# Bias strip built by shifted reads of an SBUF table instead of a DRAM copy, with the first slots reordered

## The edit

- The DRAM tensor and its store are gone. Sixteen DMAs, one for each head, read the negated table in SBUF: all 128 rows of head h come from partition h, with a step of one element, and go to the 128 partitions of the strip. Each group of four heads has a semaphore, and VectorE waits for a group when it comes to it. The table now lies in the storage of `y` and `yT`, so VectorE's first write of `y` waits for the last group.
- The bucket table is loaded on ScalarE's DMA queue, and TensorE runs 7 instead of 14 filler matmuls ahead of the table's matmul; later fillers go from 2 and 3 to 1.
- The copies of the turned normalised rows (`xnT`, `xnTr`) go from ScalarE to VectorE, `xn2` is scaled in part before q's bits, and ScalarE fills group 0's outer strip before it copies the centred rows. VectorE waits for those rows after slot 0's row maximum.
- k's path matmuls come inside slot 0, its leaves and numbers a slot later, and v's logits, leaves and numbers a slot later too.

```diff
@@ -140,7 +140,6 @@
         nbd = pT[:, 0, 2].rearrange("p t q -> p (t q)")
         nbq = pT[:, 0, 3].rearrange("p t q -> p (t q)")
         onehot_s = pt[0:BUCKETS, 0, 0:VARIED]
-        rel = pt[0:H, 1, 0:VARIED]
         att = sb("att", [P, QT, P])
         attT = sb("attT", [P, NQ])
         g1 = [sb(f"g1_{i}", [P, W1ROW]) for i in range(BUFS)]
@@ -150,8 +149,9 @@
         kT2 = sb("kT2", [P, NS])
         qT2 = sb("qT2", [P, NQ])
         v2 = sb("v2", [P, KT, P])
-        y = sb("y", [P, QT, P])
-        yT = sb("yT", [P, NQ])
+        late = sb("late", [P, 2 * NQ])
+        y, yT = late[:, 0:NQ].rearrange("p (t c) -> p t c", c=P), late[:, NQ:2 * NQ]
+        rel = late[0:H, 0:VARIED]
         den2 = sb("den2", [P, 3, QT])
 
         ps = ctx.enter_context(nc.psum_tensor("ps", [P, 8, NS], F32))
@@ -160,7 +160,7 @@
 
         TAB_B, NBQ_B, XC_B, XN_B, XR_B, XN2_B, ROWS_B = 1, 3, 6, 2, 3, 1, 5
         WARM_B = 7
-        LOGIT = {"k": ((2, 0), (3, 0)), "v": ((7, 0), (4, 0)), "f": ((5, 0), (6, 0))}
+        LOGIT = {"k": ((2, 0), (3, 0)), "v": ((7, 0), (6, 0)), "f": ((5, 0), (6, 0))}
         PATH = {"q": ((4, 0), (4, NQ)), "k": ((7, 0), (4, 0)), "v": ((7, 0), (6, 0)), "f": ((7, 0), (6, 0))}
         ID_B = {"q": 6, "k": 4, "v": 7, "f": 5}
         KB, QB, VB = (7, 6, 6, 6), (0, 6), 3
@@ -170,11 +170,12 @@
         YB, YTB, ATB, PRB, RB = (6, 5), 7, 5, 6, (7, 0)
 
...
+        STRIP = [ctx.enter_context(nc.semaphore(f"strip_in{i}")) for i in range(NG)]
         G1 = [ctx.enter_context(nc.semaphore(f"g1_in{i}")) for i in range(BUFS)]
         G2 = [ctx.enter_context(nc.semaphore(f"g2_in{i}")) for i in range(BUFS)]
         block = ctx.enter_context(nc.Block())
@@ -199,7 +200,6 @@
         def _(sp):
             sp.dma_start(acc[:, 0:QT], x[0:NQ].rearrange("(t p) c -> p t c", p=P)).then_inc(S["d_xa"], 16)
             sp.dma_start(onehot_s, onehot).then_inc(S["d_t"], 16)
-            sp.dma_start(tab_s[:], table).then_inc(S["d_t"], 16)
             sp.dma_start(cst[:], cf).then_inc(S["d_c"], 16)
             sp.dma_start(nbs[:], nb).then_inc(S["d_nb"], 16)
             sp.dma_start(nodes[:, 0], nw[:, 0]).then_inc(S["d_nq"], 16)
@@ -209,11 +209,10 @@
             sp.dma_start(nodes[:, 1:4], nw[:, 1:4]).then_inc(S["d_n"], 16)
             sp.dma_start(wv_s[:], wv).then_inc(S["d_wv"], 16)
 
-            sp.wait_ge(S["d_b"], 16)
-            for first, done in ((0, "d_u"), (H // 2, "d_u2")):
-                sp.dma_start(strip[:, first:first + H // 2, NEAR:NEAR_END],
-                             bass.AP(tensor=bias_t.tensor, offset=first * VARIED,
-                                     ap=[[1, P], [VARIED, H // 2], [1, NEAR_END - NEAR]])).then_inc(S[done], 16)
+            sp.wait_ge(S["tab_sb"], 1)
+            for h in range(H):
+                shifted = bass.AP(tensor=rel.tensor, offset=h * 2 * NQ, ap=[[2 * NQ, 1], [1, P], [1, NEAR_END - NEAR]])
+                sp.dma_start(strip[:, h, NEAR:NEAR_END], shifted).then_inc(STRIP[h // HG], 16)
             sp.dma_start(wp_s[:], wp).then_inc(S["d_w"], 16)
             sp.dma_start(bpb[:], bass.AP(tensor=bp.tensor, offset=0, ap=[[0, P], [1, P]])).then_inc(S["d_w"], 16)
 
@@ -374,23 +373,30 @@
                     V.tensor_reduce(nmax[:, r:r + 1], b_, X, ALU.max, negate=True).then_inc(S["mx"], 1)
                     return
                 h, qt = divmod(u, QT)
+                g = h // HG
                 if u % (QT * HG) == 0:
-                    dve.wait_ge(S["filled"], 2 * (h // HG) + 2)
+                    dve.wait_ge(S["filled"], 2 * g + 2)
+                    dve.wait_ge(STRIP[g], 16 * HG)
                 V.tensor_tensor_reduce(out=b_, in0=b_, in1=strip[:, h, P * qt:P * qt + NS], scale=1.0, scalar=HIGHEST,
                                        op0=ALU.add, op1=ALU.min, accum_out=nmax[:, r:r + 1]).then_inc(S["mx"], 1)
 
-            dve.wait_ge(S["logit"], 2)
-            V.tensor_scalar(bits[:, 0, :, 0:NQ], ps[:, 0:2, 0:NQ], 0.0, None, ALU.is_gt).then_inc(S["bit"], 2)
-            dve.wait_ge(S["ln_r"], 1)
             for i in range(KT):
+                if i == QT:
+                    dve.wait_ge(S["logit"], 2)
+                    V.tensor_scalar(bits[:, 0, :, 0:NQ], ps[:, 0:2, 0:NQ], 0.0, None, ALU.is_gt).then_inc(S["bit"], 2)
+                if i == 0:
+                    dve.wait_ge(S["ln_r"], 1)
                 V.tensor_scalar(xn2[:, i, :], xc[:, i, :], st[:, 11, i:i + 1], None, ALU.mult).then_inc(S["ln_xn2"], 1)
+            dve.wait_ge(S["xnT_ps"], 1)
+            V.tensor_scalar(xnT[:], bank(XN_B), 2.0, None, ALU.mult).then_inc(S["xnT_sb"], 1)
             numbers("q")
+            dve.wait_ge(S["xnT_ps"], 2)
+            V.tensor_scalar(xnTr[:], quarter(XR_B, 0, QT), -2.0 * float(D) ** -0.5, None, ALU.mult).then_inc(S["xnTr_sb"], 1)
             dve.wait_ge(S["xn2T_ps"], 1)
             V.tensor_copy(xn2T[:], bank(XN2_B)).then_inc(S["xn2T_sb"], 1)
             keys_rest(0)
             queries_rest(0)
             decide("k")
-            dve.wait_ge(S["rows_ok"], 1)
 
             def join(n):
 
@@ -401,18 +407,17 @@
                                 ).then_inc(S["joined"], 1)
 
             def slot(s):
-                if s == 0:
-                    dve.wait_ge(S["d_u"], 16)
-                if unit_at(s) == UNITS // 2:
-                    dve.wait_ge(S["d_u2"], 16)
                 if s < RINGS:
                     row_max(s)
+                if s == 0:
+                    dve.wait_ge(S["rows_ok"], 1)
                 if s == 1:
+                    keys_rest(1)
+                if s == 2:
                     numbers("k")
-                if s == 2:
-                    keys_rest(1)
+                if s == 3:
                     decide("v")
-                if s == 4:
+                if s == 5:
                     numbers("v")
                 for n in range(EARLY_TILES):
                     mine = [k for tile, k in leaf_columns(s) if tile == n]
@@ -454,6 +459,7 @@
             dve.wait_ge(S["fold"], EARLY_TILES)
             V.tensor_copy(v2[:, KT - 1, :], quarter(LAST_B, 0)).then_inc(S["v2_last"], 1)
             dve.wait_ge(S["rden"], 1)
+            dve.wait_ge(STRIP[NG - 1], 16 * HG)
             for i in range(QT):
                 dve.wait_ge(S["o2"], i + 1)
                 V.scalar_tensor_tensor(y[:, i, :], quarter(YB[i], 0), den2[:, 2, i:i + 1], xn2[:, i, :], ALU.mult, ALU.add
@@ -505,6 +511,7 @@
             A = nc.scalar
 
             act.dma_start(acc[:, QT:KT], x[NQ:NS].rearrange("(t p) c -> p t c", p=P)).then_inc(S["d_xb"], 16)
+            act.dma_start(tab_s[:], table).then_inc(S["d_tab"], 16)
             act.dma_start(far_s[:], bass.AP(tensor=far.tensor, offset=0, ap=[[0, P], [H, 2], [1, H]])).then_inc(S["d_far"], 16)
 
             def fill(g):
@@ -522,8 +529,6 @@
             A.activation(st[:, 4, :], st[:, 3, :], ACT.Sqrt, bias=eps[:, 0:1]).then_inc(S["rt_out"], 1)
             act.wait_ge(S["tab_ps"], 1)
             A.activation(rel, ps[0:H, TAB_B, 0:VARIED], ACT.Copy, scale=-1.0).then_inc(S["tab_sb"], 1)
-            act.wait_ge(S["tab_sb"], 1)
-            act.dma_start(bias_t, rel).then_inc(S["d_b"], 16)
             act.wait_ge(S["xc_ps"], 1)
             A.activation(xcT[:], quarter(XC_B, 0, QT), ACT.Copy).then_inc(S["xc_sb"], 1)
             act.wait_ge(S["nbq_ps"], 1)
@@ -552,16 +557,13 @@
 
             leaves("q")
             A.activation(warm[:, 1:2], nc.const_aps.tensor(1.0, (P, 1), F32), ACT.Exp)
-            act.wait_ge(S["xnT_ps"], 1)
-            A.activation(xnT[:], bank(XN_B), ACT.Copy, scale=2.0).then_inc(S["xnT_sb"], 1)
-            A.activation(xnTr[:], quarter(XR_B, 0, QT), ACT.Copy, scale=-2.0 * float(D) ** -0.5).then_inc(S["xnT_sb"], 1)
             keys_high(0)
             queries_high(0)
+            act.wait_ge(S["d_far"], 16)
+            fill(0)
             for i in range(KT):
                 last = A.activation(quarter(ROWS_B, i), xc[:, i, :], ACT.Copy, scale=st[:, 11, i:i + 1])
             last.then_inc(S["rows_ok"], 1)
-            act.wait_ge(S["d_far"], 16)
-            fill(0)
 
             def exps(r):
                 u = unit_at(r)
@@ -619,14 +621,14 @@
                 if s in GROUP_AT and GROUP_AT[s] < NG - 1:
                     group_out(GROUP_AT[s])
                 if s == 0:
-                    leaves("k")
+                    keys_high(1)
                     act.wait_ge(S["v_ps"], 1)
                     act.wait_ge(S["zeroed"], 4)
                     A.activation(vz[:].rearrange("p a (j c) -> p a j c", c=HR + D)[:, :, :, 0:D],
                                  bank(VB).rearrange("p (a j d) -> p a j d", j=HG, d=D), ACT.Copy).then_inc(S["v_sb"], 1)
                 if s == 1:
-                    keys_high(1)
-                if s == 3:
+                    leaves("k")
+                if s == 4:
                     leaves("v")
                 if s == QUERIES_AT + 1:
                     queries_high(1)
@@ -680,8 +682,9 @@
```

(37 more changed lines are left out.)

## What the kernel has to compute

```python
def attention(x):                          # H = 16, D = 8, N = 512
    q, k, v = split(x @ w_qkv.T)
    scores = q @ k.T * D ** -0.5 + rel_bias_table[bucket(key - query)]
    return softmax(scores) @ v @ w_proj.T + b_proj

def fff(x, nw, nb, w1, b1, w2, b2, act):   # one tree: 255 nodes, 256 leaves of width 16
    node = 0
    for _ in range(8):
        node = 2 * node + 1 + (x . nw[node] + nb[node] > 0)
    leaf = node - 255
    return act(x @ w1[leaf] + b1[leaf]) @ w2[leaf] + b2[leaf]

def ffn(x):
    xn = (x - mean) / sqrt(std + 1e-5)
    q, k, v = (fff(xn, ..., relu) for each tree)
    y = xn + softmax(q @ k.T / sqrt(128)) @ v
    return y + fff(y, ..., gelu)

xn = layernorm(x)
out = x + attention(xn) + ffn(xn)
```

## Where the time went without the edit

| | before |
|---|---|
| median of 3 runs | 156.08 us (155.68 to 156.16) |
| the profiled execution | 156.82 us |
| its span, slowest core (core 5) | 154.8 us; the cores span 145.0 to 154.8 us |
| busy: PE, DVE, ACT, POOL | 131.6, 97.2, 88.4, 57.6 us |
| chain that ended last | PE 34%, DMA 26%, DVE 20%, ACT 7% |
| table store to DRAM, issue to landing | 4.3 us |
| DVE waits for first-layer gathers | 10.4 us in 6 waits |

### Profiler output for the unedited kernel

One profiled execution on the slowest core, in us unless ns is written; L12 is line 12 of the kernel. 1 busy time (PEld: TensorE's weight loads), 2 busy tenths in 40 slices (PEclk: granted clock), 3 DMA queues, 4 the chain that ended last, 5 costly groups with the idle time before them and its releaser, 6 DMA issues.

```text
span 154.8 us, 2563 instructions; the slowest of 8 cores (145.0 to 154.8 us)
## 1 busy us (share of the span) xinstructions
PE 131.6 (85%) x760; PEld 87.3 (56%) x760; DVE 97.2 (63%) x529; ACT 88.4 (57%) x228; POOL 57.6 (37%) x65
## 2 busy tenths in 40 slices
PE   6987685595699999739999778998978999978994
PEld 2354433332338868426668545696953464536993
DVE  0923261987579686559496999959276347953312
ACT  3157640934986963918483986757337554599100
POOL 7302700278773838680280880710004600005000
PEclk9999999869655999975899999999998555555699
DMA  4861999999999998999999992000000799100001
GB/s 89 146 213 26 190 232 312 349 339 325 283 301 286 323 300 244 330 338 361 321 335 340 338 351 108 4 0 2 0 0 0 228 419 423 56 0 4 0 0 34
DMA packets 8093, 30.76 MB, mean 199 GB/s; under 512 B 992, under 2 KB 4624, under 8 KB 5008
## 3 DMA queue, kind: packets, MB, share of 16 engines
q0 software_dynamic: 3456, 26.05, 48.9%
q1 hardware_dynamic: 4176, 4.37, 12.2%
q10 hardware_dynamic: 448, 0.18, 0.4%
HBM read 30.44 MB, written 0.16 MB: 198 GB/s over the span
## 4 chain that ended last, share of the span: by engine, by line
PE 34%; DMA 26%; DVE 20%; ACT 7%; POOL 6%; issue 5%; ACTq 0%; DVEq 0%; POOLq 0%
DMA g<-in_w1b,idx 26%; PE ps L920 7%; DVE g L364 6%; PE ps L770 6%; DVE g L400 4%; PE ps L762 4%; PE ps L680 4%; POOL g L230 4%; PE ps L803 3%; DVE ps L379 3%; PE ps L786 3%; ACT g L608 2%; DVE g L439 2%; ACT pT L589 2%; POOL g L249 2%
## 5 line engine op out<-in xcount | busy, mean ns | idle before, releaser
L364 DVE CUSTOM_DVE_ANT_0 g<-g,ps 128x128 f32<-128x128 f32 x160 | 35.3, 281 | 10.4 <-DMA g<-in_w1b,idx 10.4
L577 ACT ACTIVATE pt<-ps,nmax 128x512 f32<-128x512 f32 x32 | 21.9, 685 | 25.8 <-DVE nmax L379 25.6
L249 POOL TENSOR_TENSOR g<-g,act_h 128x1280 f32<-128x1280 f32 (+1 forms) x11 | 23.5, 2137 | 20.8 <-ACT act_h L666 17.4
L379 DVE CUSTOM_DVE_ANT_0 ps<-ps,strip 128x512 f32<-128x512 f32 x32 | 22.2, 694 | 9.7 <-PE ps L762 5.7
L589 ACT ACTIVATE pT<-ps 128x512 f32<-128x512 f32 x32 | 19.0, 592 | 15.8 <-PE ps L770 15.8
L770 PE MATMUL ps<-cst,pt 128*128 128x128 f32 x136 | 27.8, 341 | 0.0
L230 POOL DMA_INDIRECT g<-in_w1b,idx x12 | 12.2, 1015 | 35.6 <-DVE idx L343 33.8
L770 PEld LDWEIGHTS ps<-cst,pt 128*128 128x128 f32 x136 | 18.6, 171 | 11.3 <-issue 8.9
L608 ACT ACTIVATE g<-g,act_h 128x128 f32<-128x128 f32 x72 | 22.3, 396 | 0.2
L762 PE MATMUL ps<-ks,qs 32*128 32x512 f32 x32 | 19.4, 606 | 3.4 <-ACT pt L577 3.4
L803 PEld LDWEIGHTS ps<-cst,g 128*128 128x128 f32 x132 | 18.0, 213 | 3.6 <-issue 3.6
(11 more groups left out here) (128 smaller groups left out, 150.3 us busy)
## 6 DMA issues: line engine op xcount, KB each, us to landing
strip<-bias_t SPq DMA_DIRECT2D x2, 1240.0 KB, 27.9
nodes<-in_nw SPq DMA_DIRECT2D x1, 384.0 KB, 7.2
wk_s<-in_wk SPq DMA_DIRECT2D x1, 256.0 KB, 6.5
wq_s<-in_wq SPq DMA_DIRECT2D x1, 256.0 KB, 6.7
g<-in_w1b,idx POOLq DMA_INDIRECT x12, 19.9
g<-in_w2b,idx POOLq DMA_INDIRECT x12, 18.5
cst<-in_cf SPq DMA_DIRECT2D x1, 130.0 KB, 3.5
cbt<-in_cb SPq DMA_DIRECT2D x1, 128.5 KB, 3.3
```

Source lines behind the costliest of these rows:

```text
L249: G.tensor_tensor(w, w, act_h[:, n, first:first + count].unsqueeze(2).to_broadcast([P, count, P]), ALU.mult).then_inc(S["mul2"], 1)
L364: last = V.tensor_tensor_reduce(out=w[:, k, :], in0=w[:, k, :], in1=rows, scale=1.0, scalar=0.0, op0=ALU.mult, op1=ALU.add, accum_out=hid[ ...
L379: V.tensor_tensor_reduce(out=b_, in0=b_, in1=strip[:, h, P * qt:P * qt + NS], scale=1.0, scalar=HIGHEST, op0=ALU.add, op1=ALU.min, accum_o ...
L577: A.activation(pt[:, r % 2, :], bank(SB_[r % 2]), ACT.Exp, scale=-1.0, bias=nmax[:, r:r + 1], accum_out=den[:, qt, h:h + 1]).then_inc(S["e ...
```

## A guess before measuring

VectorE was taken to open the slots where the change acts, with DMA engines full from 16 to 90 us. Gains of 4.0 and 1.5 less 2.0 make 3.5 us: 156.08 - 3.5 = 152.6 us, range 148 to 162.

## Measured

Change in run time: +20.9%.

| | before | after |
|---|---|---|
| median (range) | 155.88 us (154.68 to 156.16) | 189.13 us (186.39 to 191.07) |
| ratio to before | | 1.209, 95% interval 1.198 to 1.220 |
| the profiled execution, span | 156.82 us, 154.8 us | 191.07 us, 188.8 us |
| busy: PE, DVE, ACT, POOL | 131.6, 97.2, 88.4, 57.6 us | 131.4, 98.4, 88.0, 58.0 us |

The kernel became 33 us slower, and the engines' work is the same within 1.2 us: the difference is waiting. The profiled execution is the slowest of the four runs after the change, of which the quickest took 186.39 us. The first fence holds the strip's and the gathers' lines of the page after: the DMA queues (packets, MB, share of 16 engines' span), and the strip among the DMA issues. They answer to rows 3.

A forecast was written before the change was run, and what follows sets the result against it.

The forecast's parts named there:

- the 2.54 MB of strip reads: Strip copies, issued about 6 us sooner, cross largely from 12 to 16 us; some 1.5 us gained off the full stretch.
- its 4.0 us wait: VectorE's idle time until the bias strip's first half landed at 25.95 us; losing it was counted as 4.0 us gained.
- The strongest way to the other side: Reading each head from one partition at 21.5 GB/s: first four heads take 29.5 us, slot 0 starts near 40, kernel 162.5 us.
- The 7.5 us of DMA time: Full DMA time of the strip's 2.54 MB at 339 GB/s, upper bound of the gain, counted as given back in the 162.5 us.
- k's later slot: k's leaf path runs one slot later, slot 0 to slot 1, about 2.1 us; counted as a loss of 2.0 us.
- the moved copies: Turned copies on VectorE instead of ScalarE: cost about what they free there, no term in the sum.
- The sum of 3.5 us: Total gain: 4.0 us for the strip, plus some 1.5 of bytes moved off the full stretch, less 2.0 for k's later slot.

## Review

### Why the prediction was wrong

The time went from 155.88 to 189.13 us, where 152.6 was forecast with a range of 148 to 162. The main cause: the change makes all 128 rows of a head leave one SBUF partition, and its port, the path that it shares with its neighbours towards the DMA engines, gives 26 to 27 GB/s to all sixteen engines together. The same sixteen DMAs out of all 128 partitions moved 319 GB/s from 12 to 16 us, where the changed kernel had 26, and the kernel then took 153.49 us; put into the old kernel alone, the one-partition reads took it to 187.93 us.

1. The forecast had much of the 2.54 MB of strip reads cross from 12 to 16 us, when the DMA engines were nearly free. This is the step that failed. That stretch moved 0.11 MB. The forecast took a free stretch of the DMA engines for a free path, and its sum had no term for a source of one partition; the only rate that it put on the strip reads was 339 GB/s. A head of 158,720 bytes (128 rows of 1,240) at 26.5 GB/s needs 6.0 us, and sixteen in a row would need 96 us, by estimate. The Trainium skill, "SBUF — State Buffer", section "Door 1: The DMA port swizzle", has 27.6 GB/s for transfers that touch partitions 0 to 3 alone and says that these four lie on one port. The 26 to 27 GB/s read here agree, and so do the 62 and 48 GB/s once the heads were issued in the order 0, 4, 8, 12.

2. The first row maximum was to lose its 4.0 us wait. It waited 13.5 us, and slot 0 began at 34.09 instead of 25.95 us: some 8 us of the loss. VectorE waits for a group of four heads, which at 6.0 us each is 24 us of reading; the first of these DMAs was issued at 7.09 us.

3. The strongest way to the other side was named rightly, as one partition giving only what one engine moves, and mis-sized: it put the first row maximum near 40 us and the kernel at 162.5 us. That row maximum came at 34.09 us, even earlier, and yet the kernel took 189.13 us. What was missing is the second cost: while the DMA engines crawl through the slow reads, other queues' packets get little of them. A strip packet took 0.52 instead of 0.106 us of its engine, and the strip's queue took 882 instead of 302 engine-us. The gathers for k's tiles, issued from 40.24 us on, got 0.17 MB in the 6 us from 46 to 52, where the gathers of the kernel before got 1.60 MB; VectorE's waits for first-layer weights rose from 10.4 to 38.5 us, one of them 23.0 us. With rows of half the length the first row maximum came at 21.14 us and the kernel still took 164.46 us; with the reads spread over 128 partitions it came at 20.8 us and the kernel took 153.49 us. These 11 us are this cost by itself, at half the bytes. How it comes about stays open. The gather packets were not slower (25 in 6.6% of 16 x 6 engine-us are 0.25 us each, before 212 in 83.1% are 0.38 us), there were fewer of them; but a gather also writes to all 128 partitions, the slow ones among them, and no run tells this from mere waiting behind the strip's packets. The 7.5 us of DMA time that this way counted as given back never were; the strip took more of it, not less. The Trainium skill, "DMA: Bandwidth & Descriptors", section "Back-pressure in remote DMA", says of copies between cores that stalled writes stall the source engine's other queues. Here slow reads within one core had much the same effect on the gathers' queue, as the 0.17 MB show.

4. Of the other parts of the change, k's later slot was counted as a loss of 2.0 us and the moved copies at nothing. With the table read from DRAM again and everything else changed the kernel took 158.81 us beside 156.63, with overlapping ranges: they are not the cause, and no gain of theirs is seen.

5. The sum of 3.5 us is close to what a kernel gained that this one is not: with the source spread over 128 partitions the ratio to before was 0.974 (interval 0.964 to 0.984), about 4 us. Only the total was compared; no run shows its terms, so the closeness may be luck.

The forecast gave a slower kernel a chance of 0.40. It said that no row of the kernel before had such a read in it and that the rate was open, and still let the sum go by the fast rate; even its price for the slow way, 162.5 us, was some 27 us too low.

### What to carry to other kernels

Before a DMA gets a new source, count the partitions that it touches on both sides, not only the bytes and the free time of the engines: many rows out of one partition, or out of four neighbours, ran at 26 GB/s here, a twelfth of what 128 partitions gave. Such a transfer also costs whoever shares the DMA engines, so price it in engine time (packets times time per packet) and look for what queues behind it. A "busy" share of 0.8 with 26 GB/s beside it is the sign of it in a profile.

### What the runs showed of the hardware that was not expected

- The time of a packet is not a property of its size: 1,240 B took about 0.52 us out of one partition, 0.106 us out of one small DRAM table, and 0.052 us out of 128 partitions, all to the same strip (620 B out of one partition: 0.25 us).
- Reading the 2.54 MB out of a table of 27 KB in DRAM, which looked like the detour, reached 179 to 184 GB/s from 16 to 20 us, seven times the single SBUF partition.
- The hold-up of the gathers is uneven: on core 6 they got nothing from 16 to 24 us, though the first was issued at 15.89 and the fourth at 19.84, then 1.04 MB in the 4 us from 28 to 32, then 0.17 MB in the 6 us from 46 to 52. What decides which queue an engine serves at such a time stays open.
- Issuing plain DMAs can block too: SyncE needed 65.4 us to issue sixteen of them, and 8.7 us when their source was DRAM.
